# Attention biases as a weight row, another order of units, and normalisations on ScalarE

## The diff under test

The weights of queries and keys get their bias as a row. A normalised token sums to zero over its 128 features, so row 0 of the weights can be subtracted from all rows; feature 0 of the token is then replaced by the constant 16, and row 0 of the weights by (bias + 1) / 16. The products then hold q + 1 and k + 1. The fourth matmul of the keys, its row `bkr` and the ReLU of the queries are gone; queries and keys both take exp(p - 1) on ScalarE, and VectorE makes max(min(exp, 1), p) from PSUM. GpSimd's `wsplit` has two more operations, and SyncE loads row 0, broadcast, and the biases.

The normalisations of the attention and of the second feed-forward go to ScalarE as rstd * x + (-mean * rstd), the last term being made by VectorE. The order of steps is new throughout: units of batch 0 now stand ahead of the statistics of the other batches, and the loads of weights, x and zeros are interleaved in another order. The first feed-forward's `norm` stays on VectorE.

```diff
 ORDER = """
-stats.0.0.0.2 stats.0.0.2.4 stats.0.1.0.4 marks norm.0.0.0.2 norm.0.0.2.4 tr.0.0.0.2.C norm.0.1.0.4 tr.0.0.2.4.C
-tr.0.1.0.4.C lg.0.0.C lg.0.1.C glog.0.0 rank.0.0 stats.0.2.0.4 stats.0.3.0.4 probs.0.0 bias.A norm.0.2.0.4
-norm.0.3.0.4 glog.0.1 up.0.0 up.0.1 down.0.0 up.0.2 consts down.0.1 tr.0.2.0.4.C tr.0.3.0.4.C lg.0.2.C glog.0.2
+stats.0.0.0.2 stats.0.0.2.4 norm.0.0.0.2 bias.A ldx.0.0 ldx.0.1 norm.0.0.2.4 tr.0.0.0.2.C tr.0.0.2.4.C lg.0.0.C
+glog.0.0 up.0.0 rank.0.0 probs.0.0 up.0.1 stats.0.1.0.4 stats.0.2.0.4 norm.0.1.0.4 down.0.0 up.0.2 stats.0.3.0.4
+down.0.1 up.0.3 norm.0.2.0.4 tr.0.1.0.4.C down.0.2 up.0.4 lg.0.1.C marks glog.0.1 gain tr.0.2.0.4.C norm.0.3.0.4
...
         # SyncE
-            sp.dma_start(gw[:, :], gate_w).then_inc(small_loaded, 16)
-            sp.dma_start(gb[:, :], gate_b.partition_broadcast(P)).then_inc(small_loaded, 16)
             load_expert(1)
...
+            sp.dma_start(gw[:, :], gate_w).then_inc(small_loaded, 16)
+            sp.dma_start(gb[:, :], gate_b.partition_broadcast(P)).then_inc(small_loaded, 16)
             sp.dma_start(x[:, ST:2 * ST, :], x_v[:, ST:2 * ST, :]).then_inc(x_loaded[1], 16)
             load_expert(2)
+            sp.dma_start(x[:, 2 * ST:3 * ST, :], x_v[:, 2 * ST:3 * ST, :]).then_inc(x_loaded[2], 16)
             load_expert(3)
-            sp.dma_start(x[:, 2 * ST:3 * ST, :], x_v[:, 2 * ST:3 * ST, :]).then_inc(x_loaded[2], 16)
+            sp.dma_start(x[:, 3 * ST:, :], x_v[:, 3 * ST:, :]).then_inc(x_loaded[3], 16)
             load_expert(4)
-            load_expert(5)
-            sp.dma_start(x[:, 3 * ST:, :], x_v[:, 3 * ST:, :]).then_inc(x_loaded[3], 16)
-            load_expert(6)
-            load_expert(7)
...
-            for a, b in ((0, 24), (24, 48), (48, 72), (72, 96), (96, per)):
+            fill(0, 24)
+            load_expert(5)
...
+            fill(24, 48)
+            load_expert(6)
+            fill(48, 72)
+            load_expert(7)
+            fill(72, 96)
+            fill(96, per)
...
+                sp.dma_start(row0[u], att_w[u][0, :].partition_broadcast(P)).then_inc(aw_loaded[u], 16)
+                sp.dma_start(km[0:1, u, :], b.rearrange("h m -> (h m)").rearrange("(a n) -> a n", a=1)).then_inc(aw_loaded[u], 16)
         # TensorE, K
-                        split3(ps(st)[:, cs], xh[:, n % 2, ts_], xl[:, n % 2, ts_], Ah[:, 1, cs], Al[:, 1, cs], True, False)
-                        last = nc.tensor.matmul(ps(st)[:, cs], ones2[:, :], bkr[:, cs], start=False, stop=True)
+                        last = split3(ps(st)[:, cs], xh[:, n % 2, ts_], xl[:, n % 2, ts_], Ah[:, 1, cs], Al[:, 1, cs], True, True)
         # ScalarE
+                elif kind == "norm" and a[0] != FFN1:
...
+                    act.wait_ge(centre_ready, place[st] - FIRST_NORMS + 1)
+                    for t in range(t0, t1):
+                        dst = xn[:, ST * n + t, :] if j == ATT else tok_of(j, n)[:, t, :]
+                        last = nc.scalar.activation(dst, x[:, ST * n + t, :], ACT.Identity, bias=centre[:, s, t:t + 1], scale=rstd[:, s, t:t + 1])
+                    last.then_inc(row_ready, 1)
...
-                    if r == FFN2 and k == 0:
-                        act.wait_ge(feature_ready, len(feature_use))
...
-                    nc.scalar.copy(xh[:, n % 2, :], ps(st)[:, 0:TOK]).then_inc(axh_ready, 1)
-                elif kind == "K":
+                    nc.scalar.activation(xh[:, n % 2, :], ps(st)[:, 0:TOK], ACT.Identity, bias=row_add[:, :], scale=row_keep[:, :])\
+                        .then_inc(axh_ready, 1)
+                elif kind in ("K", "Q"):
...
                     nc.scalar.activation(X[:, fslot(k), :], ps(st), ACT.Exp, bias=less1[:, :]).then_inc(X_ready, 1)
-                elif kind == "Q":
...
-                    if n == 0:
-                        act.wait_ge(b_full, PER_FFN)
-                    for q in range(2):
-                        cs = slice(q * BANK, (q + 1) * BANK)
-                        bias = cols[:, 32 + 2 * j + q:33 + 2 * j + q]
-                        nc.scalar.activation(X[:, fslot(k), cs], ps(st)[:, cs], ACT.Exp, bias=bias)
-                        last = nc.scalar.activation(R[:, fslot(k), cs], ps(st)[:, cs], ACT.Relu, bias=bias)
-                    last.then_inc(X_ready, 1)
         # VectorE
+                        nc.vector.scalar_tensor_tensor(centre[:, s, t0:t1], mv[:, s, t0:t1, 0], -1.0, rstd[:, s, t0:t1], ALU.mult, ALU.mult)\
+                            .then_inc(centre_ready, 1)
...
-                    nc.vector.tensor_tensor(xl[:, n % 2, :], ps(st)[:, 0:TOK], xh[:, n % 2, :].bitcast(F32), ALU.subtract)\
-                        .then_inc(ax_ready, 1)
+                    nc.vector.scalar_tensor_tensor(xl[:, n % 2, :], ps(st)[:, 0:TOK], row_max[:, 0:1], xh[:, n % 2, :].bitcast(F32),
+                                                   ALU.max, ALU.subtract).then_inc(ax_ready, 1)
...
-                    nc.vector.scalar_tensor_tensor(dst, X[:, fslot(k), :], 1.0, R[:, fslot(k), :], ALU.min, ALU.add)\
+                    nc.vector.scalar_tensor_tensor(dst, X[:, fslot(k), :], 1.0, ps(("Q", n, i)), ALU.min, ALU.max)\
                         .then_inc(feature_ready, 1)
         # GpSimd, wsplit
-                    pool.wait_ge(aw_loaded[u], 16)
+                    pool.wait_ge(aw_loaded[u], 48)
+                    link(nc.gpsimd.tensor_tensor(stage[:, u, :], stage[:, u, :], row0[u], ALU.subtract))
+                    link(nc.gpsimd.tensor_scalar(stage[0:1, u, :], km[0:1, u, :], 1.0, 1.0 / ROW0, ALU.add, ALU.mult))
```

More of the change, by code:

```diff
@@ L35 @@
 FAR = -3.0e38
+ROW0 = 16.0
 WARM_UP = 12
@@ L62 @@
[L62 to L76, removed]
@@ new lines @@
+up.0.7 down.0.6 up.0.8 down.0.7 up.0.9 down.0.8 up.0.10 down.0.9 ldx.0.2 ldx.0.3 up.0.11 ldx.0.4 sc.0.1 st.0.0 ldx.0.5
+regs.0.8 sc.0.2 down.0.10 up.0.12 down.0.11 up.0.13 down.0.12 up.0.14 st.0.1 ldx.0.6 regs.0.9 plan.0.C down.0.13
+tin.0.0.C st.0.2 ldx.0.7 up.0.15 down.0.14 tin.0.1.C up.0.16 down.0.15 regs.0.10 st.0.3 sc.0.3 ldx.0.8 consts
+tin.0.2.C up.0.17 regs.0.11 st.0.4 down.0.16 tin.0.3.C up.0.18 ldx.0.9 down.0.17 tin.0.4.C up.0.19 down.0.18 tin.0.5.C
+wsplit.0 xsh.0.0 up.0.20 ldw1.0.8 regs.0.12 down.0.19 tin.0.6.C st.0.5 ldw2.0.8 ldx.0.10 ldw1.0.9 regs.0.13 st.0.6
@@ new lines @@
+ldw2.0.9 up.0.21 down.0.20 tin.0.7.C up.0.22 ldx.0.11 ldw1.0.10 regs.0.14 st.0.7 ldw2.0.10 down.0.21 prep.0 prep.1
+prep.2 ostats.0.0.0.2 tin.0.8.C up.0.23 down.0.22 ldx.0.12 bvwo.A ldw1.0.11 tin.0.9.C up.0.24 regs.0.15 st.0.8
+ldw2.0.11 down.0.23 tin.0.10.C up.0.25 wvT.A down.0.24 tin.0.11.C up.0.26 down.0.25 tin.0.12.C ldx.0.13 ldw1.0.12
+up.0.27 down.0.26 regs.0.16 st.0.9 tin.0.13.C ldw2.0.12 ldx.0.14 ldw1.0.13 regs.0.17 st.0.10 ldw2.0.13 ldx.0.15
+ldw1.0.14 regs.0.18 ostats.0.0.2.4 st.0.11 ldw2.0.14 ldx.0.16 up.0.28 down.0.27 tin.0.14.C up.0.29 down.0.28
@@ new lines @@
+tin.0.15.C VW.0.A fin.0.0.0.2 fin.0.0.2.4 ldw1.0.15 st.0.12 ldw2.0.15 ldx.0.17 stats.1.0.0.4 up.0.30 wsplit.1
+down.0.29 gat.0.1.0.2 tin.0.16.C up.0.31 ldw1.0.16 down.0.30 tin.0.17.C up.0.32 down.0.31 tin.0.18.C up.0.33 st.0.13
+VW.1.A ldw2.0.16 ldx.0.18 norm.1.0.0.4 ldw1.0.17 st.0.14 down.0.32 up.0.34 down.0.33 xT.0.C down.0.34 K.0.0 K.0.1
+K.0.2 Kf.0.0 Kf.0.1 gat.0.1.2.4 K.0.3 kv.0.0 kv.0.1 ldw2.0.17 ldw1.0.18 Q.0.0 Kf.0.2 Kf.0.3 Qf.0.0 Q.0.1 xsh.0.1
+Qf.0.1 kv.0.2 comb.0.1 Q.0.2 Q.0.3 st.0.15 Qf.0.2 ldw2.0.18 ostats.0.1.0.4 Qf.0.3 ksum.0 kvout.0 kv.0.3 fin.0.1.0.4
@@ new lines @@
+den.0 stats.1.1.0.4 denz.0 norm.1.1.0.4 G.0 st.0.16 z.0.0 z.0.1 xT.1.A z.0.2 K.1.0 Kf.1.0 z.0.3 out.0.0 gat.0.2.0.4
+out.0.1 xsh.0.2 gat.0.3.0.4 comb.0.2 K.1.1 st.0.17 ostats.0.2.0.4 Kf.1.1 K.1.2 kv.1.0 fin.0.2.0.4 K.1.3 stats.1.2.0.4
+Kf.1.2 Kf.1.3 kv.1.1 out.0.2 comb.0.3 out.0.3 Q.1.0 norm.1.2.0.4 Qf.1.0 Q.1.1 Qf.1.1 kv.1.2 xT.2.A kv.1.3 oT.0
+stats.2.0.0.4 outc.0 Q.1.2 Q.1.3 ksum.1 K.2.0 Qf.1.2 Qf.1.3 K.2.1 den.1 st.0.18 ldx.2.0 kvout.1 ostats.0.3.0.4 K.2.2
+Kf.2.0 Kf.2.1 K.2.3 norm.2.0.0.4 denz.1 Kf.2.2 Kf.2.3 kv.2.0 kv.2.1 tr.2.0.0.4.A z.1.0 G.1 z.1.1 lg.2.0.A glog.2.0
@@ new lines @@
+rank.2.0 xsh.0.3 out.1.0 Q.2.0 kv.2.2 Qf.2.0 kv.2.3 z.1.2 kvout.2 pos.2.0.A probs.2.0 sc.2.0 Q.2.1 fin.0.3.0.4 Q.2.2
+Qf.2.1 out.1.1 stats.1.3.0.4 out.1.2 Qf.2.2 z.1.3 ksum.2 Q.2.3 norm.1.3.0.4 outc.1 Qf.2.3 out.1.3 G.2 xT.3.A ldx.2.1
+ldx.2.2 oT.1 K.3.0 K.3.1 den.2 stats.2.1.0.4 Kf.3.0 K.3.2 K.3.3 Kf.3.1 kv.3.0 kv.3.1 norm.2.1.0.4 denz.2 ldx.2.3
+Kf.3.2 Kf.3.3 z.2.0 tr.2.1.0.4.A z.2.1 z.2.2 out.2.0 z.2.3 lg.2.1.A glog.2.1 ldx.2.4 out.2.1 out.2.2 Q.3.0 Q.3.1
+rank.2.1 Qf.3.0 Qf.3.1 out.2.3 pos.2.1.A probs.2.1 outc.2 ksum.3 oT.2 stats.2.2.0.4 Q.3.2 Qf.3.2 sc.2.1 Q.3.3 kv.3.2
@@ new lines @@
+den.3 Qf.3.3 norm.2.2.0.4 denz.3 tr.2.2.0.4.A lg.2.2.A glog.2.2 rank.2.2 st.2.0 ldx.2.5 regs.2.8 kv.3.3 st.2.1 ldx.2.6
+pos.2.2.A sc.2.2 probs.2.2 regs.2.9 st.2.2 G.3 ldx.2.7 regs.2.10 z.3.0 z.3.1 z.3.2 out.3.0 z.3.3 kvout.3 outc.3
+plan.2.A out.3.1 out.3.2 out.3.3 tin.2.0.C oT.3 stats.2.3.0.4 st.2.3 tin.2.1.C up.2.0 tin.2.2.C xsh.2.0 up.2.1
```

(103 more changed lines are left out.)

61 lines of the change are left out of this document (10 added, 51 removed).

## What the kernel has to compute

```python
def layernorm(x):
    m, v = x.mean(-1), x.var(-1)
    return (x - m) / sqrt(v + 1e-5)

def ffn(x):                       # 8 experts, the best 2 of each token count
    logits = (x @ gate_w + gate_b) / 0.9
    p = softmax(where(in_top2(logits), logits, -inf))
    h = gelu(x @ w1[e] + b1[e])                    # 128 -> 512, for each expert e
    out = sum_e p[e] * (h @ w2[e] + b2[e])         # 512 -> 128
    return layernorm(out) * ln_g + ln_b

def attention(x):
    q, k, v = x @ wq + bq, x @ wk + bk, x @ wv + bv
    qm, km = elu(q) + 1, elu(k) + 1
    kv = einsum('nshd,nshm->nhmd', km, v)
    z = 1 / (einsum('nlhd,nhd->nlh', qm, km.sum(1)) + 1e-6)
    return einsum('nlhm,hmf->nlf', einsum('nlhd,nhmd,nlh->nlhm', qm, kv, z), wo) + bo

x = x + 0.5 * ffn(layernorm(x))
x = x + attention(layernorm(x))
x = x + 0.5 * ffn(layernorm(x))
```

## The kernel as it stood

| | |
|---|---|
| time, median of 3 runs (lowest to highest) | 514.95 us (514.43 to 515.1) |
| the profiled execution's own time | 512.07 us |
| its span in the profile | 510.3 us |
| TensorE matmul busy | 462.1 us, 91% of the span |
| VectorE, ScalarE, GpSimd busy | 247.1, 211.2, 209.2 us |
| matmuls with the bias row of the keys (L688) | 32, 15.8 us |
| ScalarE, ReLU of the queries (L867) | 32, 22.5 us |
| ScalarE, exponentials of the queries (L866) | 32, 22.4 us |
| VectorE, normalisations of the attention and the first feed-forward (L962, to `xn`) | 32, 10.6 us |
| VectorE, normalisations of the second feed-forward (L962, to `tokr`) | 16, 7.7 us |
| first `up` product begins | 18.70 us |
| first scatter on the chain that ended last | 47.33 us |
| attention, roughly | 171 to 362 us |

### One profiled run, no edit

The page is one execution under the profiler, slowest core; times in us unless marked ns, Lnnn a source line. Parts: engine busy times, 40 slices in busy tenths (PEclk is TensorE's granted clock), DMA queues, the critical chain, the costliest instruction groups (busy, mean ns, idle before and its releaser), DMA issues.

```text
span 510.3 us, 8053 instructions
## 1 busy us (share of the span) xinstructions
PE 462.1 (91%) x2673; PEld 368.5 (72%) x2673; DVE 247.1 (48%) x706; ACT 211.2 (41%) x488; POOL 209.2 (41%) x314
## 2 busy tenths in 40 slices
PE   4999996999999998699999997988899899998991
PEld 4789995999999654346555644654599798998890
DVE  4755253221021358786678867677614000136662
ACT  1234442545554464217433521710454444454440
POOL 3773771056010476765252326487302000177510
PEclk9589997999999998899899899977999999999996
DMA  8994111127766100110000000001223677112200
GB/s 260 368 426 165 52 48 58 31 74 216 205 166 193 41 22 1 51 32 0 2 0 2 0 1 15 26 33 41 63 64 97 207 209 231 48 55 60 63 22 10
DMA packets 54367, 46.71 MB, mean 92 GB/s; under 512 B 4739, under 2 KB 47796, under 8 KB 53686
## 3 DMA queue, kind: packets, MB, share of 16 engines
q1 hardware_dynamic: 50500, 39.35, 24.8%
q0 software_dynamic: 3072, 6.30, 4.0%
q10 hardware_dynamic: 754, 0.55, 0.3%
HBM read 29.14 MB, written 17.04 MB: 90 GB/s over the span
## 4 chain that ended last, share of the span: by engine, by line
PE 59%; POOL 11%; DVE 10%; issue 8%; SPq 5%; DMA 3%; ACT 2%; DVEq 0%; POOLq 0%; ACTq 0%
PE psA L627 15%; PE psB L646 14%; PE psC L758 5%; PE psB L707 5%; POOL sorted L1304 5%; POOL got L1319 4%; PE psA L553 4%; PE psA L688 3%; PE psA L555 3%; PE psA L554 3%; DVE qm L1214 2%; PE psA L749 2%; POOL rstd L1254 1%; PE psC L581 1%; PE psC L603 1%
## 5 line engine op out<-in xcount | busy, mean ns | idle before, releaser
L827 ACT ACTIVATE R<-psA,cols 128x256 f32<-128x256 f32 x192 | 75.2, 476 | 80.8 <-PE psA L627 80.8
L646 PEld LDWEIGHTS psB<-W,R 128*128 128x128 f32 x768 | 93.8, 193 | 6.9 <-ACT R L827 3.2
L646 PE MATMUL psB<-W,R 128*128 128x128 f32 x768 | 94.5, 276 | 3.1 <-ACT R L827 2.4
L1319 POOL DMA_INDIRECT got<-sorted,slots x48 | 46.5, 969 | 90.6 <-DMA sorted<-ysb 75.8
L627 PE MATMUL psA<-xTd,W 128*128 128x256 f32 x256 | 66.7, 408 | 0.0
L1253 POOL TENSOR_SCALAR ve<-mv 128x4 f32<-128x4 f32 (+1 forms) x23 | 8.6, 373 | 127.0 <-DVE mv L925 126.5
L627 PEld LDWEIGHTS psA<-xTd,W 128*128 128x128 f32 x256 | 50.2, 206 | 6.7
L827 ACT ACTIVATE R<-psA,b1o 128x256 f32<-128x256 f32 x88 | 34.5, 475 | 31.6 <-PE psA L627 31.6
L1099 DVE TENSOR_TENSOR ysb<-psB,b2r 128x256 f32<-128x256 f32 x22 | 9.3, 425 | 72.8 <-PE psB L646 72.8
L646 PEld LDWEIGHTS psB<-wr,R 128*128 128x128 f32 x352 | 42.7, 192 | 1.1
L646 PE MATMUL psB<-wr,R 128*128 128x128 f32 x352 | 42.8, 275 | 0.0
(11 more groups left out here) (232 smaller groups left out, 763.8 us busy)
## 6 DMA issues: line engine op xcount, KB each, us to landing
wr<-in_L_ffn_w_dram SPq DMA_DIRECT2D x44, 256.0 KB, 3.2
sorted<-qm SPq DMA_DIRECT2D x5, 1536.0 KB, 15.4
xsb<-sorted SPq DMA_DIRECT2D x38, 128.0 KB, 3.0
sorted<-ysb SPq DMA_DIRECT2D x38, 128.0 KB, 2.0
W<-in_L_ffn_w_dram SPq DMA_DIRECT2D x14, 256.0 KB, 6.1
b2r<-in_L_ffn_b_dram SPq DMA_DIRECT2D x22, 64.0 KB, 3.5
x<-in_L_attn_x_dram SPq DMA_DIRECT2D x3, 256.0 KB, 6.5
got<-sorted,slots POOLq DMA_INDIRECT x48, 2.5
```

The costliest lines, as they stand in the source:

```text
L646: last = nc.tensor.matmul(bank(g)[:, t * P:(t + 1) * P], hid[:, g % 2, c * ROWS + t * P:c * ROWS + (t + 1) * P], w[:, c, :], start=(c == 0 ...
L827: last = nc.scalar.activation(hid[:, g % 2, cs], ps(st)[:, cs], ACT.Gelu, bias=bias)
L1319: nc.gpsimd.indirect_dma_start(out=got[:, c % 2, k, t, :], out_offset=None, in_=xs[:, :], in_offset=bass.IndirectOffsetOnAxis(ap=slots[:, ...
```

## A guess before measuring

TensorE was taken to set the attention's pace, busy 41.38 of 49.00 us at its start. Sum: 515 - 17 (bias) - 3 (attention) + 1 (longer normalisation chain) - 3 (start) = 493 us, range 484 to 504 us.

## On the chip

Change in run time: -3.6%.

The changed kernel takes 495.55 us (median of 4 runs, 493.75 to 498.37) where the kernel before took 514.69 us beside it: a ratio of 0.9636 with a 95% interval of 0.9587 to 0.9685, some 19 us less. The profiled execution has a span of 494.3 us, 16.0 us less than the 510.3 us before.

| stretch | before, us | after, us | difference |
|---|---|---|---|
| start to the first key product | 169.01 | 162.16 | -6.9 |
| first key product to the first block product of the second feed-forward | 193.66 | 184.96 | -8.7 |
| from there to the end | 147.63 | 147.18 | -0.4 |

The account below looks back on a forecast made before the run.

Parts of the forecast that it names:

- The bias: Attention keys: a half tile costs 1.34 us with the bias product, 0.80 without; 0.54 us off each of 32 halves, 17 us.
- The queries and normalisations: Attention: cheaper query feature (1221 instead of 1436 ns) and VectorE rid of 32 normalisations gain 3 us; longer normalisation chain returns 1.
- The start: Batch 0's first units no longer behind batch 1's transposes and logits, last batch's x loaded earlier; 3 us of 4.9 idle.
- The filling with zeros: At the start: it still has to end before the first scatter, so only 3 us were counted there.
- The second feed-forward: After the attention: stays bound by TensorE and by its tail; no term in the sum.
- The strongest way to end slower: Batch 0's units starve on weights, routing held up 10 us, normalisations wait behind exponentials: 522 us; slower had chance 0.05.

## Looking back

### Why the prediction came out on the right side, and which of its terms were off

**The main cause.** The gain is the key bias matmuls that are gone and the earlier start. The kernel before with these two alone (no bias matmul, new order of the first feed-forward and of the loads, the attention as it was) took 494.23 us; the changed kernel takes 495.55 us. One by one they give 13.8 and 5.6 us. The forecast of 493 us came out this near partly by luck: it counted 3.2 us too much for the bias and 2 us for the queries and normalisations that did not show, and 2.6 us too little for the start.

**The bias, forecast at 17 us, all on TensorE's path.** Measured: 13.8 us out of the kernel before, and 15.3 us when a matmul of zeros was put back into the changed one. Two errors partly cancelled. A half tile without a bias was priced at 0.80 us, from the first half of a tile of queries; keys show the same in a first half behind a wait, 0.81 us in the changed kernel, but 0.70 us in a half that follows another half, so up to 0.64 us were freed 32 times, some 20 us. But not nearly all of it lay on the path: with the bias matmuls alone taken out of the kernel before, a third of the 20 us did not come out, and TensorE waited 6 us longer for GpSimd's sums of the keys and VectorE's key maps. In the changed kernel TensorE's idle time in the attention rose from 17.6 to 28.8 us. An engine that is busy for 176 of 194 us has others close behind it.

**The queries and normalisations, forecast at 3 us gained and 1 us given back.** This is the step that failed. With the new query map, the normalisations on ScalarE and the new order of the attention, the kernel is not measurably faster than without them: 495.55 against 494.23 us, ratios 0.9636 and 0.9588 with intervals that overlap (the kernel without them also leaves the bias out, and what the weight row costs was not measured). The forecast read shorter operations (1436 to 1216 ns, nearly the 1221 ns it gave) as time; VectorE and ScalarE had room in the old order. Taken back alone out of the changed kernel, the normalisations cost 6.3 us and the ReLU 11.4 us, more than they can have given, as these two, the bias matmul put back (15.3 us) and the start add up to twice the gain. The likely reason, not shown by a run of its own, is that the new order is arranged for the new operations. What in the new order of the attention eats the time that the moves should give is not settled. Two things stand in the changed kernel's trace. GpSimd's gathers and scatters come in runs of eight that hold its queue for 10 us; placing two of these runs later cost 11.8 us, as other work that TensorE needs then stood behind them, so this neither proves nor clears them. And VectorE stood still more often while GpSimd worked on tiles of 128 x 1024: its 24 operations that join gathered rows and add them to x took 15.2 us in the attention, against 8.4 us in the kernel before and 10.5 us in the one with no bias matmul and the new start alone; the longest such stretch stands right ahead of a normalisation that TensorE waited 2.9 us for.

**The start, forecast at 3 us.** Measured 5.6 us alone. The mechanism was right (batch 0's units ahead of batch 1's transposes and logits, x loaded earlier), the size was half: it was priced by the 4.9 us that TensorE idled in front of the first block. That idle time did not shrink, it is 6.1 us after. What counted was that scatters and units all moved: the first `up` product from 18.70 to 11.87 us, the first scatter from 47.33 to 43.34 us, the first block from 84.48 to 78.22 us. From the first scatter to the first block it also took 34.9 instead of 37.2 us; the two operations that GpSimd had between its scatters before (for `gain` and `shift`) now stand ahead of them. The filling with zeros, which the forecast kept as a bound, did not decide in either kernel: the first scatter followed VectorE's computation of the slots.

**The second feed-forward, forecast as unchanged.** It was: 147.6 us before and 147.2 us after, from its first block product to the end.

**The strongest way to end slower** did not come: the first units did not starve on weights long enough to hold the routing up. The first `up` product came 6.8 us earlier than before, with a wait of 1.6 us for the gate's bias, which is now loaded behind expert 1.

### What to carry to other kernels

Price a removed instruction by the same group of instructions without it, in the middle of a row and not at its start, and then ask who would end next: here a third of the freed time went to waits on two other engines that had looked harmless. Adding one part to the old kernel and taking one part out of the new one answer different questions; where the order of work was arranged for the new operations, taking one back also charges it for an order that has no place for it. Before a step is placed later in a list that every engine walks, look at what will stand behind it on each of them. When idle time stands before a late event, an earlier start of the whole chain can pay although that idle time stays.

### What the runs showed of the hardware

**A matmul over two rows cost more than one over 128.** With the bias product, a half tile of keys took 1.34 us in the kernel before; the three full products take 0.70 us in the changed one, each starting 0.23 us after the last. In the timeline of before the bias product starts 0.33 us after its neighbour, the next product 0.41 to 0.43 us after the bias product and the one after that 0.34 us later. So 0.64 us for two rows of 512 columns, where 128 rows take 0.23 us: the bias matmul also slowed the products around it. The zeros put back into the changed kernel show the same spacing, 1.31 to 1.34 us from half to half.

**The granted clock halves after short stretches that look harmless.** In the changed kernel TensorE ran 32 small products, then waited 2.8 us for a normalised token near 280 us. Busy time by stretch around it (length, PE, PEld, DVE, ACT, POOL, granted clock, DMA):

```profile
276.00:281.40 5.40, 2.58 (x34) 1.76 (x33) 3.69 (x3) 1.90 (x6) 3.39 (x4) 1.00 0.04 13
281.40:284.00 2.60, 1.51 (x9) 1.05 (x10) 1.50 (x3) 1.21 (x2) 0.00 (x0) 0.69 0.00 0
284.00:288.00 4.00, 4.00 (x10) 3.14 (x11) 1.66 (x10) 1.12 (x1) 1.21 (x2) 0.50 0.00 0
288.00:291.00 3.00, 3.00 (x35) 1.37 (x34) 1.66 (x2) 1.11 (x1) 0.00 (x0) 0.80 0.00 0
291.00:295.00 4.00, 4.00 (x19) 2.92 (x16) 3.88 (x7) 2.00 (x2) 2.39 (x1) 1.00 0.00 0
```

The clock is at its upper level (1.00, 2.4 GHz) before and during the wait, at 0.50 (1.2 GHz) for the key products behind it, each 0.43 us after the one before instead of 0.23, and back at 1.00 from 291 us. In the kernel before it also fell, to 0.51 to 0.63 from 242 to 246 us, behind 16 matmuls of a single column each and a wait of only 0.4 us. The same 16 matmuls without a wait, at 271.63 us in the changed kernel, had 1.00 beside and behind them. Over the attention of one execution each, the missing share of the clock times the length is about 14 us in both kernels, and 22 us where the bias matmul was put back. The Trainium skill, page "TensorE: Matmul & The Clock Gate", section "What's actually happening", has a clock gate behind a 2.4 GHz source that in its idle state passes half of the pulses; the trace's 0.50 agrees.

**VectorE stood still while GpSimd read large tiles.** In the chain of the changed kernel, VectorE's addition to x (two inputs in SBUF) stood still while GpSimd added keys (start us, us, what):

```profile
216.75 0.15 DVE x L1161
216.90 2.16 issue
219.06 0.87 DVE x L1161 x3
```

GpSimd's timeline has that addition from 216.64 us for 2.34 us:

```profile
216.64 2.34 POOL L1395 TENSOR_TENSOR kt<-km 128x1024 f32<-128x1024 f32 x1
```

It ends at 218.98 us, and VectorE goes on at 219.06 us. It happened again a little later, and for longer. Four operations of VectorE that join gathered rows took 4.65 us, where the same four take 1.13 us at 207.59 us; GpSimd's next two additions (timeline, second line) ran beside them, and the normalisation that TensorE waited 2.9 us for stands right behind:

```profile
223.39 4.65 DVE got L1138 x4
...
222.60 5.02 POOL L1395 TENSOR_TENSOR kt<-kt,km 128x1024 f32<-128x1024 f32 x2
```

In the attention of three kernels (before, changed, and with no bias matmul and the new start alone) such groups of four took 2.7 to 4.6 us in the six cases in which a GpSimd operation over 128 x 1024 (an addition of keys, or the product `Gs`) ran beside them, and 1.13 to 1.14 us in the other twelve. The Trainium skill, page "SBUF — State Buffer", section "Who interferes with whom", states that a VectorE instruction with two inputs in SBUF contends with a GpSimd instruction that reads SBUF, for ports that only one of them can hold; the trace agrees, with 2.2 and 3.5 us lost in these two places.
